# Sums by source in two tables, and a node stage without GpSimd

## What was changed

- `sum_high_table` is added as a second table. In each step the first two tiles add into `sum_table`, the last two into `sum_high_table`, each pair with semaphores of its own; equal sources are merged within 256 edges, so the 0/1 matrices, the products with them and the reductions over them have half the columns.
- The new table is zeroed in `attention_edges`, one 256 KB store per step.
- In `gated_nodes` PE adds the two tables in PSUM (two products with the identity) and adds the bias to `x3` (identity, and a row of ones times the bias); the addition and the product that POOL did are DVE's, the copy of the biased rows out of PSUM is ACT's.

```diff
-        self.rel_b_rep = tile("rel_b_rep", [P, TILES, D])
+        self.ones32 = tile("ones32", [1, P])
+        self.rel_b_row = tile("rel_b_row", [1, TILES, D])
+HALF = ROWS // 2
...
-def add_rows(pool, table, tile, idx, sem):
-
-    for t in range(TILES):
+def add_rows(pool, table, tile, idx, parts, sem):
+
+    for t in parts:
         pool.indirect_dma_start(out=table, out_offset=bass.IndirectOffsetOnAxis(ap=idx[:, t:t + 1], axis=0),
                                 in_=tile[:, t, :], in_offset=None, compute_op=ALU.add).then_inc(sem, 16)
 
...
         run, run_ready = ph.made("run", [D, ROWS])
         att, att_ready = ph.made("att", [D, ROWS])
         res, res_ready = ph.made("res", [P, TILES, D], 4)
+        zero, zero_ready = ph.sb("zero", [P, ROWS]), ph.sem("zero_ready")
+        zeroed = ph.dma_sems("zeroed")
         minus_low, minus_low_ready = ph.sb("minus_low", [D, 1]), ph.sem("minus_low_ready")
         scattered = ph.dma_sems("scattered")
         pool_turn, top_carried = ph.sem("pool_turn"), ph.sem("top_carried")
...
                     if begun(i - 4):
                         sp.wait_ge(keep_spread, i - 3)
                     sp.dma_start(flat(at(col, u)), col_values_of(scratch, i)).then_inc(at(col_in, u), 16)
+                    sp.dma_start(rows_of(scratch["sum_high"][0:size.rows, :], i), zero[:, :]
+                                 ).then_inc(at(zeroed, u), 16)
                 j = i - 3
                 if live(j, S):
                     if begun(j - 4):
                         sp.wait_ge(at(scattered, u - 3), moved(j - 4, u - 3, TILES))
                     sp.dma_start(at(row, u - 3)[:, :], row_values_of(scratch, j)).then_inc(at(row_in, u - 3), 16)
+            sp.wait_ge(zero_ready, 1)
             run_steps(sp, body, S, 3)
+            for u in range(SLOTS):
+                sp.wait_ge(zeroed[u], all_moved(S, u))
 
         @block.gpsimd
         def _(pool):
...
 
         @block.vector
         def _(dve):
+            dve.memset(zero[:, :], 0.0).then_inc(zero_ready, 1)
             dve.memset(minus_low[:, :], -LOW).then_inc(minus_low_ready, 1)
             dve.memset(top[0][:, 0:1], 0.0).then_inc(top_carried, 1)
 
...
         mine, mine_ready = ph.made("mine", [P, TILES])
         hdt, hdt_ready = ph.made("hdt", [D, TILES, P])
         msg, msg_ready = ph.made("msg", [P, TILES, D])
-        same, same_ready = ph.made("same", [P, TILES, ROWS], 4)
-        spare = ph.slots(TILES, "spare", [P, ROWS])
+        same, same_ready = ph.made("same", [P, TILES, HALF], 4)
+        spare = ph.slots(TILES, "spare", [P, HALF])
         last_place, last_ready = ph.made("last_place", [P, TILES])
         chosen, chosen_ready = ph.made("chosen", [P, TILES])
         gap, gap_ready = ph.made("gap", [P, TILES])
...
         target, target_ready = ph.made("target", [P, TILES], 4, I32)
         sums, sums_ready = ph.made("sums", [D, TILES, P])
         res, res_ready = ph.made("res", [P, TILES, D], 4)
-        added = ph.dma_sems("added")
+        added_low, added_high = ph.dma_sems("added_low"), ph.dma_sems("added_high")
         pool_turn, dve_turn = ph.sem("pool_turn"), ph.sem("dve_turn")
         turned, proj_done = ph.sem("turned"), ph.sem("proj_done")
         sums_done, out_done = ph.sem("sums_done"), ph.sem("out_done")
...
                     pool.wait_ge(res_ready, j + 1)
                     if begun(j - 1):
 
-                        pool.wait_ge(at(added, u - 5), moved(j - 1, u - 5, TILES))
+                        pool.wait_ge(at(added_low, u - 5), moved(j - 1, u - 5, 2))
                     pool.sem_inc(pool_turn, 1)
-                    add_rows(pool, scratch["sum"], at(res, u), at(target, u), at(added, u))
+                    add_rows(pool, scratch["sum"], at(res, u), at(target, u), (0, 1), at(added_low, u))
+                    if begun(j - 1):
+
+                        pool.wait_ge(at(added_high, u - 5), moved(j - 1, u - 5, 2))
+                    pool.sem_inc(pool_turn, 1)
+                    add_rows(pool, scratch["sum_high"], at(res, u), at(target, u), (2, 3), at(added_high, u))
             run_steps(pool, body, S, 4)
             for u in range(SLOTS):
-                pool.wait_ge(added[u], all_moved(S, u, TILES))
+                pool.wait_ge(added_low[u], all_moved(S, u, 2))
+                pool.wait_ge(added_high[u], all_moved(S, u, 2))
 
         @block.vector
         def _(dve):
...
                         dve.wait_ge(last_ready, j)
                     dve.sem_inc(dve_turn, 1)
                     for t in range(TILES):
-                        ins = dve.tensor_tensor_reduce(spare[t][:, :], at(same, u - 1)[:, t, :], k.place_row[:, :],
+                        half = slice(t // 2 * HALF, (t // 2 + 1) * HALF)
+                        ins = dve.tensor_tensor_reduce(spare[t][:, :], at(same, u - 1)[:, t, :], k.place_row[:, half],
                                                        1.0, 0.0, ALU.mult, ALU.max, at(last_place, u - 1)[:, t:t + 1])
                     ins.then_inc(last_ready, 1)
                     dve.tensor_tensor(at(gap, u - 1)[:, :], at(mine, u - 1)[:, :], k.dump_row[:, :], ALU.subtract
...
                     if begun(i - 4):
                         dve.wait_ge(last_ready, i - 3)
                     for t in range(TILES):
-                        ins = dve.tensor_scalar(at(same, u)[:, t, :], at(keys, u)[:, :], at(mine, u)[:, t:t + 1],
+                        half = slice(t // 2 * HALF, (t // 2 + 1) * HALF)
+                        ins = dve.tensor_scalar(at(same, u)[:, t, :], at(keys, u)[:, half], at(mine, u)[:, t:t + 1],
                                                 None, ALU.is_equal)
                     ins.then_inc(same_ready, 1)
                 if live(j, S):
...
                                       ).then_inc(shift_ready, 1)
                     dve.wait_ge(shift_ready, j + 1)
                     if begun(j - 4):
-                        dve.wait_ge(at(added, u - 1), moved(j - 4, u - 1, TILES))
+                        dve.wait_ge(at(added_low, u - 1), moved(j - 4, u - 1, 2))
+                        dve.wait_ge(at(added_high, u - 1), moved(j - 4, u - 1, 2))
                     dve.tensor_tensor(at(target, u - 1)[:, :], at(shift, u - 1)[:, :], k.dump_row[:, :], ALU.add
                                       ).then_inc(target_ready, 1)
             run_steps(dve, body, S, 1)
...
                 if live(j, S):
                     act.wait_ge(out_done, j + 1)
                     if begun(j - 4):
-                        act.wait_ge(at(added, u - 3), moved(j - 4, u - 3, TILES))
+                        act.wait_ge(at(added_low, u - 3), moved(j - 4, u - 3, 2))
+                        act.wait_ge(at(added_high, u - 3), moved(j - 4, u - 3, 2))
                     act.activation(at(res, u - 3)[:, :, :], at(ps_r, u - 3)[:, :, :], ACT.Copy).then_inc(res_ready, 1)
                 j = i - 2
                 if live(j, S):
...
                     if begun(j - 2):
                         pe.wait_ge(sums_ready, j - 1)
                     for t in range(TILES):
-                        ins = pe.matmul(flat(at(ps_s, u)), at(msg, u)[:, t, :], at(same, u - 2)[:, t, :],
-                                        start=(t == 0), stop=(t == TILES - 1))
+                        half = slice(t // 2 * HALF, (t // 2 + 1) * HALF)
+                        ins = pe.matmul(flat(at(ps_s, u))[:, half], at(msg, u)[:, t, :], at(same, u - 2)[:, t, :],
+                                        start=(t % 2 == 0), stop=(t % 2 == 1))
                     ins.then_inc(sums_done, 1)
             run_steps(pe, body, S, 3)
 
...
 
     S = size.steps
     with Phase(nc, "n4") as ph:
-        z, z_in = ph.loaded("z", [P, TILES, D])
+        low, low_in = ph.loaded("low", [P, TILES, D])
+        high, high_in = ph.loaded("high", [P, TILES, D])
         x2, x2_in = ph.loaded("x2", [P, TILES, D])
         zn, zn_ready = ph.made("zn", [P, TILES, D])
         zw, zw_ready = ph.made("zw", [P, TILES, D])
...
         x3, x3_ready = ph.made("x3", [P, TILES, D], 4)
         base, base_ready = ph.made("base", [P, TILES, D], 4)
         x3_out, base_out = ph.dma_sems("x3_out"), ph.dma_sems("base_out")
-        pool_turn = ph.sem("pool_turn")
+        z_done, base_done = ph.sem("z_done"), ph.sem("base_done")
         norm = Norm(ph, "norm")
+        ps_z, ps_b = ph.banks("z"), ph.banks("b")
         block = ph.ctx.enter_context(nc.Block())
 
         @block.sync
...
             def body(i, u):
                 if live(i, S):
                     if begun(i - 4):
-                        sp.wait_ge(zn_ready, i - 3)
-                    sp.dma_start(flat(at(z, u)), rows_of(scratch["sum"][0:size.rows, :], i)).then_inc(at(z_in, u), 16)
+                        sp.wait_ge(z_done, i - 3)
+                    sp.dma_start(flat(at(low, u)), rows_of(scratch["sum"][0:size.rows, :], i)
+                                 ).then_inc(at(low_in, u), 16)
```

(109 more changed lines are left out.)

## What the kernel has to compute

```python
# layer 3 (x is the input with the first two layers added, h = relu(layernorm(x)))
proj_edge = (h @ W_node)[dst]
proj_radial = edge_attr_32 @ W_edge
m_node = segment_sum(proj_edge * proj_radial, src, num_segments=50000)
cat = concatenate([h @ W_center_node, m_node], axis=-1)
x = x + layernorm(cat @ W_concat_node, ln_weight, ln_bias)
...
# layer 4: one 128x128 product per relation, mean by (dst, relation), sum, then
x = x + (out + bias)
```

## Baseline

| what | value |
|---|---|
| median of three runs | 6727.2 us |
| profiled execution, its span | 6726.86 us, 6725.1 us |
| busy: POOL, DVE, PE, ACT | 65%, 61%, 58%, 34% of the span |
| POOL adding into `sum_table` (L552), 392 DMAs | 659.8 us busy, 383.4 us idle before them |
| granted TensorE clock, mean over the span | 0.761 of full speed |

### One profiled run, no edit

One profiled execution on the slowest core, in us unless ns is written; L12 is line 12 of the kernel. 1 busy time (PEld: TensorE's weight loads), 2 busy tenths in 40 slices (PEclk: granted clock), 3 DMA queues, 4 the chain that ended last, 5 costly groups with the idle time before them and its releaser, 6 DMA issues. The chain is left out here.

```text
span 6725.1 us, 77949 instructions
## 1 busy us (share of the span) xinstructions
PE 3922.6 (58%) x14034; PEld 2341.5 (35%) x14034; DVE 4128.5 (61%) x11066; ACT 2269.6 (34%) x4611; POOL 4403.4 (65%) x3737
## 2 busy tenths in 40 slices
PE   1666664000577777658965567777720048878876
PEld 1444442000344444434445544444410013333332
DVE  7333334666688888674455566666659976666664
ACT  1333333333343434335555521111123332222222
POOL 2777776777677777600057756666665568888887
PEclk9776677555777788758977778888865568888888
DMA  8344444887222222195467755555546633333333
GB/s 225 117 123 123 127 131 143 268 264 244 65 55 57 62 64 65 53 401 173 153 218 233 225 142 101 104 103 101 102 117 213 213 108 43 43 44 43 43 43 37
DMA packets 767166, 872.41 MB, mean 130 GB/s; under 512 B 212895, under 2 KB 425587, under 8 KB 767105
## 3 DMA queue, kind: packets, MB, share of 16 engines
q1 hardware_dynamic: 440656, 453.86, 23.6%
q0 software_dynamic: 200704, 185.92, 15.7%
q10 hardware_dynamic: 125744, 231.99, 9.5%
HBM read 452.69 MB, written 464.35 MB: 136 GB/s over the span
## 5 line engine op out<-in xcount | busy, mean ns | idle before, releaser
L544 POOL DMA_INDIRECT at_first_table<-n_h,n_first_edge x784 | 812.1, 1036 | 826.6 <-ACT n_h L226 588.3
L552 POOL DMA_INDIRECT sum_table<-e_res,e_target x392 | 659.8, 1683 | 383.4 <-DMA sum_table<-e_res,e_target 117.1
L1961 PE MATMUL e_m<-e_by_rel,rel_w 128*128 128x512 f32 x1568 | 811.3, 677 | 0.0
L552 POOL DMA_INDIRECT out<-e_res,e_target x392 | 619.1, 1579 | 134.1 <-issue 107.4
L1090 PE MATMUL e_hs<-ident,e_hs 128*128 128x128 f32 x392 | 93.9, 384 | 832.5 <-DMA e_hs<-h_table,e_idx 832.5
L544 POOL DMA_INDIRECT att_table<-e_res,e_row x392 | 462.5, 1180 | 140.6 <-issue 140.3
L536 POOL DMA_INDIRECT e_x<-x,e_idx x392 | 379.1, 967 | 242.5 <-DMA e_idx<-idx 123.2
L536 POOL DMA_INDIRECT e_hs<-h_table,e_idx x392 | 409.7, 1045 | 131.7 <-issue 118.6
L1961 PEld LDWEIGHTS e_m<-e_by_rel,rel_w 128*128 128x128 f32 x1568 | 331.8, 217 | 428.5 <-issue 428.5
L1898 DVE SCALAR_TENSOR_TENSOR e_by_rel<-e_y,e_part_t 128x512 f32<-128x512 f32 x784 | 477.8, 682 | 0.0
L536 POOL DMA_INDIRECT e_xs<-x_table,e_idx x392 | 380.5, 971 | 134.8 <-issue 127.2
(11 more groups left out here) (242 smaller groups left out, 10688.8 us busy)
## 6 DMA issues: line engine op xcount, KB each, us to landing
x_table<-n_x ACTq DMA_DIRECT2D x294, 256.0 KB
e_hd<-at_first_table SPq DMA_DIRECT2D x196, 256.0 KB
n_x<-x_table SPq DMA_DIRECT2D x196, 256.0 KB
mean_table<-prep_zero ACTq DMA_DIRECT2D x1, 25284.0 KB
n_mean<-mean_table SPq DMA_DIRECT2D x98, 258.0 KB
e_edge<-edge128T SPq DMA_DIRECT2D x98, 256.0 KB
at_first_table<-e_zero SPq DMA_DIRECT2D x98, 256.0 KB
gate_table<-e_gate ACTq DMA_DIRECT2D x98, 256.0 KB, 3.3
```

What stands on the lines that cost most here:

```text
L544: pool.indirect_dma_start(out=table, out_offset=bass.IndirectOffsetOnAxis(ap=idx[:, t:t + 1], axis=0), in_=tile[:, t, :], in_offset=None, ...
L552: pool.indirect_dma_start(out=table, out_offset=bass.IndirectOffsetOnAxis(ap=idx[:, t:t + 1], axis=0), in_=tile[:, t, :], in_offset=None, ...
L1961: ins = pe.matmul(flat(at(ps_m, u - 1)), k.rel_w[:, r, :], at(by_rel, u - 1)[:, r, :], start=(r == 0), stop=(r == RELS - 1))
```

## A guess before measuring

The prediction took GpSimd to set the edge stage's pace and a serial loop of DVE and PE to bound the node stage. It summed 6727 - 215 (edge) + 430 (node) + 5 (zeroing) to about 6945 us, range 6770 to 7110.

## Measured

Run time went up by 5.9%.

The kernel takes 7126.5 us (median of eight runs, 7116.7 to 7137.7) where it took 6727.5 us (median of eight runs as well): a ratio of 1.0592, 95% interval 1.058 to 1.0603. It is slower by 399 us, 16 us above the upper end of the range.

The account below looks back on a forecast made before the run.

Parts of the forecast that it names:

- The edge stage would give back 190 to 240 us: Edge stage: GpSimd's idle time goes, a step falls from 10.25 us to 8.0 to 8.4 us; 215 us less over 98 steps.
- The loop would form: Node stage: PE's order makes DVE's work, about 3.7 us, and all four 128x512 products run one after the other.
- A step of 9.3 us: Node stage: the step taken between 7.6 and 11.2 us, 4.4 us more than before, +430 us over 98 steps.
- the forecast's own worst case: Node stage: a step of 11.2 us, with the four products taking 7.2 us at half clock.
- The zeroing would cost 5 us: Zeroing adds 256 KB per step to a stage whose DMA share is 0.43, about +5 us.
- The strongest way to end faster: High clock, partly overlapping loop: node step 6.5 us (+157), edge step 7.6 us (-260), 6630 us; faster by over 0.2%: 0.12.

## Afterwards

### Why the direction was right and the size was not

I forecast 6945 us (6770 to 7110), slower; it became 7126.5 us. The main cause of the loss is a loop between PE and DVE in the node stage, run near PE's half clock (0.56 granted). PE's bias product of step i-3 needs x3, the stage's result and the last long operation of DVE in a step, and stands in PE's order ahead of the sum of the tables that DVE's next moments need, so neither works while the other does: DVE waited 7.6 us and PE 3.6 us in each step of 11.4 us. That stage took 1086 us instead of 472 us. Two runs show it. With PE's two pieces of work in the other order and nothing else changed, the stage took 378 us and the kernel 6406.5 us. With the order kept and PE fed four useless products per step, the granted clock rose from 0.56 to 1.00, the stage took 743 us and the kernel 6771.4 us. So of the 615 us that the node stage lost, at least 343 us go with the low clock (1086 against 743), and at most 271 us remain with the loop at the high clock (743 against 472); in the run with the useless products PE was busy 98%, so its own work ended a step about when the loop did.

- **The edge stage would give back 190 to 240 us, by steps of 8.0 to 8.4 us.** Right: 225 us, with steps of 8.0 to 8.4 us in the timeline. The wait for landing is covered by the other half's two issues; what remains is a restart of about 0.9 us where other issues follow after 0.30 us. About 186 us of the gain are idle time of GpSimd; 42 us are shorter additions, above all since the first of a step took 1.55 us instead of 2.06 us, which the forecast took for granted without a reason. With the edge stage's part alone kept and the node stage of before put back, the kernel took 6577.4 us, 147 us less than before, although its node stage pays 81 us for joining the tables. How much of the gain is the second table's and how much that of the halved 0/1 matrices was not tried. The Trainium skill ("DMA: Bandwidth & Descriptors", Rules for kernel authors) says that an accumulating DMA reads its destination and writes it later, and that one must wait for the earlier one's semaphore. By that rule the wait itself could not go, and no run here left it out; the change gave it time to be met, and the idle time ahead of a step became 0.9 us where it was 2.6 us.
- **The loop would form, and DVE's part of it would be about 3.7 us.** Right: PE waited 3.6 us per step for DVE (317.8 us in 88 steps), and the four products ran one after the other with it.
- **A step of 9.3 us, about halfway between 7.6 us at the high clock and 11.2 us at half clock, +430 us.** This step failed. It took a clock near 0.7 from the attention edges, because PE would be busy "about half the time" and the row for that stage showed PE busy 46% and 0.69 granted. The row was misread: a third of its window is the stage ahead, in which PE has no work, and the attention edges themselves had PE busy 72% and were granted 0.80. The node stage, busy 68%, was granted 0.56; its four products took 7.8 us and its step 11.2 us on average, the forecast's own worst case. The term measured +615 us. Put in place of +430 us, the sum comes to 6727 - 225 + 615 = 7117 us, within 10 us of the measured time. Read rightly, the row would have led further off: at 0.80 the four products come to an estimated 4.5 us, the step to 8.5 us and the sum to about 6870 us, so it was luck that the miss was no larger. What failed is the carrying over itself: in the same run the edge stage, busy 68% as well, was granted 0.90. That PE paused in each step does not tell the stages apart either: PE waited 2.6 us per step in the edge stage and in the attention edges, 3.6 us in the node stage. Shown is that work in the pause brought the node stage from 0.56 to 1.00; why the other stages with pauses were granted 0.80 and 0.90 stays open. The Trainium skill ("TensorE: Matmul & The Clock Gate", What's actually happening) says that the slow clock is the default and that activity releases it; the run with more work on PE and 1.00 granted agrees.
- **The zeroing would cost 5 us.** Too small to see: the attention edges took 1085 us against 1087 us, with the DMA share up from 0.22 to 0.29. The 5 us by which everything ahead of the edge stage was later is within the scatter between runs: with the same zeroing in it, the kernel with PE's order turned round was 3 us earlier there than the kernel before.
- **The strongest way to end faster: the high clock and an overlap.** The forecast put it at a node step of 6.5 us, an edge step of 7.6 us and 6630 us. In the kernel as changed the loop rules the overlap out. With PE's two pieces of work in the other order the high clock and the overlap both came, and went further: a node step of 3.9 us and a kernel of 6406.5 us.

### What to carry to other kernels

In a pipelined stage, follow one engine's program order, not only the data: work for an old step that waits for the partner's last result must not stand ahead of work for the next step that the partner's first operation needs. Here two blocks of code in the wrong order were worth 720 us of 7127 us, and turned a gain of 5% into a loss of 6%. For products in such a loop, price the step at either clock and let the range reach the slower one: neither the busy share nor the pause of another stage told the clock here. And before a row is carried over, check that its window covers only the stage it stands for.

### What the runs showed of the hardware

- More work made PE faster. With eight products of 128x512 fp32 per step the node stage's step took 7.6 us at a granted clock of 1.00, with four 11.4 us at 0.56 (with DVE's 3.6 us in both).
- PE's busy share did not tell its clock. In one run it was busy 68% in two stages and granted 0.90 in the edge stage, 0.56 in the node stage; the attention edges, busy 72%, were granted 0.80.
- A product with one row to contract (a row of ones times the bias, 1x512) takes as long as one with 128 rows: 2.07 us beside 2.08 us at a granted clock of 0.56, 1.12 us for both in the records at 1.00. Adding a bias on PE is not cheap for being thin.
- DVE additions of 128x512 fp32 took 0.66 to 0.69 us where GpSimd had no work. With GpSimd's addition and product back in the node stage and one DVE addition joining the tables, two of DVE's three took 1.63 and 1.68 us, the third 0.69 us. The Trainium skill ("SBUF — State Buffer", SBUF: two separate sides) describes a port pair that the two engines share as an exclusive lock. The timeline of that run agrees: x3 (5005.91 us, 1.55 us long) and the bias addition (5007.50, 1.63) run beside GpSimd's product (5005.65, 1.26) and addition (5006.87, 1.71), the joining addition (5009.42, 0.69) while GpSimd has nothing to do.
- 1.31 MB per step in five transfers of 256 KB moved at 336 GB/s with a DMA share of 0.98, in the stage with PE's order turned round; before, the same stage moved about 213 GB/s.
